# VectorE makes two tiles of the last group's normalised input, and TensorE adds no tile of that group

## What was changed

For tiles (3,0) and (3,1) of the last group ScalarE makes no h. VectorE subtracts the mean and takes the maximum with zero, into two free regions of PSUM (`own_ps`), which needs the means only; then it multiplies by the scale and sums the two into `x_sum`. It uses relu((x - mean) * scale) = scale * relu(x - mean), the scale being positive. It then adds tiles (3,2), (3,3) and `pool_sum`. TensorE adds none of the group's tiles. ScalarE's last iteration is peeled off its loop. Two kept products on TensorE wait for VectorE's first two sums, since they write the same PSUM regions, and two gumbel loads wait for `above_mean`, since their targets hold the x of these tiles.

```diff
-        DVE_LAST = ((3, 0), (3, 1), (3, 2))
+        DVE_LAST = ((3, 0), (3, 1), (3, 2), (3, 3))
+        DVE_OWN = ((3, 0), (3, 1))
...
-        PE_ALL = PE_N * (GROUPS // 4) - MORE - 1
+        PE_ALL = PE_N * (GROUPS // 4) - MORE - 2
...
                 for s in range(8 + 2 * (i - 5), 10 + 2 * (i - 5)):
-                    sp.wait_ge(h_made, 4 * GROUPS - 15 + s)
+                    if s < 12:
+                        sp.wait_ge(h_made, 4 * GROUPS - 15 + s)
+                    else:
+                        sp.wait_ge(above_mean, s - 11)
                 load_gumbel(i)
...
-            def pass1(it, first):
+            def pass1(it, first, last):
...
                     for k in range(4):
+                        if last and (u, k) in DVE_OWN:
+                            continue
...
-            pass1(0, True)
-            with act.Fori(1, GROUPS // 4) as it:
-                pass1(it, False)
+            pass1(0, True, False)
+            with act.Fori(1, GROUPS // 4 - 1) as it:
+                pass1(it, False, False)
+            pass1(GROUPS // 4 - 1, False, True)
...
-            for n, (left, right) in enumerate(((h1[4], h1[5]), (x_sum, h1[6]), (x_sum, pool_sum))):
+            own_ps = [big[1], xwp[1]]
+            dve.wait_ge(mv_made, GROUPS)
+            dve.wait_ge(xw_kept, 2)
+            for k in range(2):
+                nc.vector.tensor_scalar(own_ps[k], x1[12 + k], mv[:, 1, k, 0:1], 0.0, ALU.subtract,
+                                        ALU.max).then_inc(above_mean, 1)
+            dve.wait_ge(rstd_made, GROUPS)
+            dve.wait_ge(above_mean, 1)
+            nc.vector.tensor_scalar(x_sum, own_ps[0], rn[:, 1, 0, 0:1], None, ALU.mult).then_inc(late_added, 1)
+            dve.wait_ge(above_mean, 2)
+            dve.wait_ge(late_added, 1)
+            nc.vector.scalar_tensor_tensor(out=x_sum, in0=own_ps[1], scalar=rn[:, 1, 0, 1:2], in1=x_sum,
+                                           op0=ALU.mult, op1=ALU.add).then_inc(late_added, 1)
+            for n, right in enumerate((h1[6], h1[7], pool_sum)):
                 if n < 2:
-                    dve.wait_ge(h_made, 4 * GROUPS + (n - 2))
+                    dve.wait_ge(h_made, 4 * GROUPS + (n - 3))
                 else:
                     dve.wait_ge(pool_added, POOL_ALL + 1)
-                if n:
-                    dve.wait_ge(late_added, n)
-                nc.vector.tensor_tensor(x_sum, left, right, ALU.add).then_inc(late_added, 1)
-            dve.wait_ge(late_added, 3)
+                dve.wait_ge(late_added, n + 2)
+                nc.vector.tensor_tensor(x_sum, x_sum, right, ALU.add).then_inc(late_added, 1)
+            dve.wait_ge(late_added, 5)
             dve.wait_ge(h_used, PE_ALL)
...
-                                                  stop=(last and u == 3 and k == 3), skip_group_check=True)
+                                                  stop=(last and u == 2 and k == 3), skip_group_check=True)
...
                     if last and u >= 2:
-                        if u == 2:
-                            pe.wait_ge(xw_kept, 2)
+                        pe.wait_ge(late_added, 4 - u)
                         kept_entry(u + 1)
```

More of the change, by code:

```diff
@@ L191, in bass_preln_graph_layer @@
         h_used = sem("h_used")
+        above_mean = sem("above_mean")
         pool_added = sem("pool_added")
```

## What the kernel has to compute

```python
h = jnp.maximum(_layernorm(x, axis=-1), 0.0)     # over the 1024 nodes
x = x + gnn(h, adj, bias, gumbel)

# gnn, cut:
x_avg  = mean of h over the 64 entries            # one 1024 x 128 matrix
x_norm = x_avg / max(norm(x_avg, axis=-1), 1e-12)
sim    = (x_norm @ x_norm.T + 1.0) * 0.5
adj    = (sim + gumbel[:, 0] > 1.0 - sim + gumbel[:, 1])   # 1024 x 1024
Wn     = weights from adj and its common neighbours
xw     = h @ weight
out    = Wn.T @ xw + bias
```

## Where the time went without the edit

| | |
|---|---|
| median of 3 runs | 817.02 us (817.02 to 817.19) |
| profiled execution, its own time | 817.04 us |
| its span in the profile | 815.2 us |
| PE busy | 790.8 us (97%) |
| DVE busy | 616.6 us (76%) |
| ACT busy | 462.6 us (57%) |
| POOL busy | 212.4 us (26%) |
| chain that ended last | PE 81%, DVE 10%, issue 4%, POOL 3%, ACT 1%, DMA 1% |
| granted TensorE clock | 1.0 |

### Its profile

The page is one execution under the profiler, slowest core; times in us unless marked ns, Lnnn a source line. Parts: engine busy times, 40 slices in busy tenths (PEclk is TensorE's granted clock), DMA queues, the critical chain, the costliest instruction groups (busy, mean ns, idle before and its releaser), DMA issues.

```text
span 815.2 us, 14680 instructions
## 1 busy us (share of the span) xinstructions
PE 790.8 (97%) x4952; PEld 441.9 (54%) x4952; DVE 616.6 (76%) x996; ACT 462.6 (57%) x558; POOL 212.4 (26%) x283
## 2 busy tenths in 40 slices
PE   2999999999999999999999999999999999999998
PEld 1544555644455555555555565656565656565654
DVE  7999667899877777777777777777777777777773
ACT  3899825555455555555555555555555555555550
POOL 3898550030043030303030303030303030303030
PEclk9999999999999999999999999999999999999999
DMA  9999940104522131313131313131313131313022
GB/s 349 408 408 410 420 171 2 53 1 155 200 93 81 71 131 72 133 68 133 69 133 67 133 67 133 68 134 67 136 65 138 62 140 61 139 64 141 15 88 95
DMA packets 29549, 109.51 MB, mean 134 GB/s; under 512 B 3408, under 2 KB 3536, under 8 KB 28496
## 3 DMA queue, kind: packets, MB, share of 16 engines
q1 hardware_dynamic: 29520, 109.13, 35.7%
HBM read 75.56 MB, written 33.55 MB: 134 GB/s over the span
## 4 chain that ended last, share of the span: by engine, by line
PE 81%; DVE 10%; issue 4%; POOL 3%; ACT 1%; DMA 1%; POOLq 0%; SPq 0%; DVEq 0%; ACTq 0%
PE psum L1446 57%; PE psum L1437 9%; PE psum L1456 8%; DVE stats L777 2%; PE psum L1309 2%; DVE stats L776 2%; PE psum L1227 2%; PE psum L1381 1%; DVE tt L986 1%; DVE region_a L978 1%; POOL rn L478 1%; POOL tt L491 1%; DVE region_a L996 1%; DMA xring<-in_x_dram 1%; PE psum L1209 1%
## 5 line engine op out<-in xcount | busy, mean ns | idle before, releaser
L1446 PE MATMUL psum<-tt,region_a 128*128 128x512 f16 x1092 | 247.6, 379 | 0.0
L1446 PE MATMUL psum<-tt,aop 128*128 128x512 f16 x1092 | 242.9, 379 | 1.7 <-DVE gout L1052 1.7
L1446 PEld LDWEIGHTS psum<-tt,aop 128*128 128x128 f16 x1092 | 106.1, 98 | 121.8 <-issue 2.1
L1446 PEld LDWEIGHTS psum<-tt,region_a 128*128 128x128 f16 x1092 | 106.8, 98 | 116.4
L555 POOL TENSOR_TENSOR cache<-cache 128x256 f32<-128x256 f32 x56 | 40.7, 727 | 446.0 <-ACT cache L737 446.0
L745 ACT ACTIVATE s<-psum 128x512 f32<-128x512 f32 x28 | 16.7, 597 | 158.3 <-PE psum L1437 158.3
L1078 DVE TENSOR_TENSOR region_a<-region_a 128x1024 f16<-128x1024 f32 x56 | 68.9, 1230 | 26.0 <-ACT region_a L728 26.0
L1061 DVE SCALAR_TENSOR_TENSOR gout<-psum,w_back,gout 128x512 f32<-128x512 f32 x55 | 41.1, 749 | 59.9 <-PE psum L1446 59.8
L1437 PEld LDWEIGHTS psum<-w,region_a 128*128 128x128 f16 x1344 | 79.7, 98 | 10.4
L1437 PE MATMUL psum<-w,region_a 128*128 128x128 f16 x1344 | 84.2, 219 | 0.0
L1052 DVE SCALAR_TENSOR_TENSOR gout<-psum,w_back,xring 128x512 f32<-128x512 f32 x106 | 77.7, 744 | 6.0 <-PE psum L1446 6.0
(11 more groups left out here) (168 smaller groups left out, 1048.9 us busy)
## 6 DMA issues: line engine op xcount, KB each, us to landing
xring<-in_x_dram SPq DMA_DIRECT2D x96, 512.0 KB, 5.9
out_dram<-gout SPq DMA_DIRECT2D x55, 512.0 KB, 3.0
region_a<-in_x_dram SPq DMA_DIRECT2D x32, 512.0 KB, 9.7
region_a<-in_L_gnn_gumbel_dram SPq DMA_DIRECT2D x3, 1024.0 KB, 12.1
out_dram<-cache SPq DMA_DIRECT2D x6, 512.0 KB, 3.0
gout<-in_L_gnn_gumbel_dram SPq DMA_DIRECT2D x2, 1024.0 KB, 13.4
xring<-in_L_gnn_gumbel_dram SPq DMA_DIRECT2D x2, 1024.0 KB, 18.0
tt<-in_L_gnn_gumbel_dram SPq DMA_DIRECT2D x1, 1024.0 KB, 16.5
```

What stands on the lines that cost most here:

```text
L1446: mm = nc.tensor.matmul(bank, a[:, j * P:(j + 1) * P], tt[:, t, part, j, :], start=(opens and j == 0 and a is hi and part == 0), stop=(j = ...
```

## Measured

About level: a run takes 0.21% less time than it did.

| | before | after |
|---|---|---|
| median, 18 runs each on the same chips | 817.11 us (816.76 to 818.0) | 815.49 us (815.07 to 816.6) |
| ratio after / before | | 0.9979 (95% interval 0.9973 to 0.9986) |
| profiled execution, its own time | 817.04 us | 815.88 us |
| its span | 815.2 us | 814.0 us |
| PE busy | 790.8 us | 789.3 us |

The account below looks back on a forecast made before the run. The prediction took TensorE to bound the kernel at the end of the first pass, with the rest chained behind the norms. Removing tile (3,3) gave 817.02 - 1.72 = 815.3 us, range 814.7 to 816.5.

Parts of the forecast that it names:

- a gain of 1.72 us: End of the first pass: tile (3,3) leaves TensorE, so the column norms start at 99.78 instead of 101.50.
- the start of the sum: The time before the change from which the forecast subtracts its gain: 817.02 us.
- VectorE's gain of 2.0 us: Ahead of the norms, VectorE's two halves were to end near 99.1 us instead of 101.1.
- the two scaled writes and three additions in 6.3 us: VectorE's work after its two subtractions into PSUM: about 6.3 us, done near 97.8.
- just about level: Squares, 0.6 us more for the first half, come out about level with TensorE's 99.78 at the norms.
- a margin of 0.1 to 0.3 us: Slack of VectorE's string before the norms; a VectorE step 0.1 us longer was said to eat it.
- ScalarE, which it put off the path: End of the first pass: ScalarE makes two tiles fewer, and its work is not on the path to the norms.
- The slower case that was named: VectorE and GpSimd block each other, or ScalarE stalls: VectorE ends some 4 us later, about 818.6 us; chance 0.06.

## Afterwards

### Why the prediction was right, and where its steps were off

**The main cause.** The time fell by 1.62 us, from 817.11 to 815.49, because TensorE no longer adds tile (3,3), 1.72 us of work that stood between its two kept products, on a string of TensorE work without a pause that ended where the column norms begin. From the start of that string to its end it was 15.86 us before and 14.14 after. With everything else of the change kept and this one tile given back to TensorE, the kernel took 817.12 us, a ratio of 0.9999 to the kernel before: without the removal of that tile, the rest of the change gains nothing. The prediction named this cause and this path.

**The forecast was 815.3 us, from a gain of 1.72 us; the time was 0.2 us more.** Half of that is the start of the sum, 817.02 us where the median of 18 executions is 817.11. The other half is the gain, 1.62 for 1.72. The first square comes level with TensorE, and the norms load the squares into TensorE as weights. Before the change the first load started at 101.23, 0.11 us ahead of its product (101.34), while the kept product was still going; after it load and product both start at 100.11, with the square ready at about 100.06. The norms' products take 1.95 us there instead of 1.84, and with the tile given back they took 1.84 again. The chance of 0.53 was put on a gain of more than 0.2% and 0.41 on less than that either way; the measured ratio of 0.9979 lies just beyond that line, and its interval, 0.9973 to 0.9986, on both sides.

**VectorE's gain of 2.0 us was mis-sized; it is 1.6.** Compared from the start of TensorE's additions, its halves end 13.89 us after it (99.99 - 86.10), before the change 15.47 us (101.11 - 85.64). The prediction had the two scaled writes and three additions in 6.3 us; from 92.00 to 98.66 they took 6.66, since each operation starts about 0.1 us after the end of the one it depends on (1.28 us of work start 1.39 us apart).

**That this cost only about 0.1 us is in part luck.** The prediction found the squares "just about level" with TensorE by adding 0.6 us, a half's square, to the end of both halves, and left a margin of 0.1 to 0.3 us. But the norms start on the square of the first half, which by its own figures was ready near 99.1, 0.7 us ahead of TensorE's 99.78. The additions were then 0.4 us later than it had them, and ScalarE's copy came in front; so the squares were level after all, by two errors that nearly cancel.

**The prediction left out ScalarE, which it put off the path.** ScalarE's copy of the first kept product stands in front of the squares and cannot start before TensorE has made that product. With the addition of `pool_sum` left out, VectorE was through 1.33 us earlier, and the squares started no earlier (13.31 us after the additions' start, 13.32 in the change), because of that copy; the time was 815.61 us. With a tile less on TensorE instead, the copy was early, and the squares again started 13.33 us after, because of VectorE; the median was 816.94 us, and 815.26 to 816.04 in the executions in which the clock held. With both left out the norms started 1.34 us earlier, and the median fell by a further 1.2 us, to 814.43. The change thus stops just where TensorE, VectorE and ScalarE end together.

**The two tiles that VectorE makes itself are needed.** They bring no time themselves, but keep VectorE off the path. When ScalarE made all four h and VectorE added them after, the halves ended 15.77 us after the additions' start instead of 13.89, and the kernel took 820.49 us. Even with the pause on TensorE filled, so that its clock held, it took 817.33 us: nothing is left of the gain.

**The slower case that was named did not come, and the real danger was another.** The prediction feared that VectorE's wide operations and GpSimd's small steps would hold each other up. GpSimd's longest small step, the power for the normaliser, took 1.02 us before and after, right beside VectorE's subtractions (90.39, within 89.52 to 91.99), which took 1.24 us each, as an addition of that size does. The Trainium skill, in "VectorE: DVE Perf Modes", section "Why PSUM operands drop a tier", says that a faster fp32 mode of VectorE needs both of its read ports into SBUF, and that any PSUM operand holds fp32 operations at one element per cycle. The 1.24 us agree, with PSUM as the output here. ScalarE's peeled loop brought no stall either: it waited 1.76 us for GpSimd's normaliser at the last iteration's second group, 1.84 before.

What the prediction did not see is TensorE's clock. When ScalarE made all four h, a pause of 1.76 us ahead of the norms was followed by a granted clock of 0.50 from 103 to 109 us, which is 1.2 GHz instead of 2.4, and by products of 3.62 and 2.94 us instead of 1.89 and 1.94. When a useless product filled that pause, with VectorE equally late, the kernel took 817.33 us instead of 820.49, that is 0.26 us more than the kernel before on the same chip instead of 3.23. The Trainium skill, in "TensorE: Matmul & The Clock Gate", section "What's actually happening", says that the gate has only these two levels and that activity is what releases it; the 0.50 and 1.00 of those microseconds agree. The change gains because it takes work off TensorE and leaves no pause behind: its granted clock was 1.00 in every microsecond from 96 to 110.

### What to carry to other kernels

When two or three engines end a stage together, taking work off one gives only what the others allow, so look at what stands in front of the meeting point on each of them, copies that serve something else included. Ahead of a stretch that TensorE bounds, do not trade its work for a pause: here a tile less, 1.72 us of work, cost 3.2 us where it left a pause of 1.76 us. And where a VectorE operation needs a value that is still being made, split it so that the part that needs only the earlier value runs in the waiting time.

### What the runs showed of the hardware

- Where a pause of 1.76 us stood ahead of the norms, TensorE's granted clock fell to 0.50 some 1.4 us after work had begun again, and stayed there for nearly 7 us of unbroken work. With a pause of 1.54 us, in the kernel that lacked one tile more on TensorE, it was 0.50 for a little over 3 us, and it did not fall in every execution: three of twelve had a mean granted clock of 1.000, and the times spread from 815.26 to 819.9 us. With that tile and `pool_sum` both left out, it fell in one execution some 3 us behind a pause of only 0.21 us. Pauses of 1.16 us before and 1.09 us after the change, ahead of the long string of additions, left it at 1.00. So the length of the last pause alone does not tell whether the clock falls; what else decides is not shown here.
- A dependent VectorE operation of 1.28 us started 1.39 us after the one before it, on which it waits (92.00, 93.39, 94.78).
- In the six kernels whose first square was ready only as TensorE reached it or later, the first weight load and the first product of the norms started within 0.01 us of each other, and the string of 16 small products took 1.95 us in five of them (2.31 in the sixth, whose clock fell in it). In the two where the load could start 0.11 us ahead, it took 1.84.
